# Attention pass of a graph network: the sums of the softmax weights become five more columns of the fp32 message matmuls

## The chip, the cores and the metric

One core of a Trainium2 chip runs the whole program. The metric is the device time of one execution in microseconds (us); less is better.

## What is computed

The graph has 12500 nodes of 64 features and 200000 edges, sorted by the node they go to (dst). Four layers follow each other, each with a residual and a layer normalisation. The change touches the first one, a graph attention layer with four heads:

```python
alpha = leaky_relu(a_src[src] + a_dst[dst], 0.2)          # one score per edge and head
alpha = exp(alpha - segment_max(alpha, dst)[dst])
denom = segment_sum(alpha, dst)
msg = h[src] * (alpha / denom[dst])[:, :, None]
out = segment_sum(msg, dst)
```

The kernel sums unnormalised messages and the weights alpha side by side and divides afterwards. In the same pass it sums the edge features (64 numbers per edge, used by the third layer) and counts the edges of each node, which is a sum of ones.

## The kernel before

The nodes lie in 98 tiles of 128. The edges lie in 392 groups of 512: 128 partitions with C = 4 edges each, and eight groups (SLOTS) make one round, written out in the program. Since the edges are sorted by dst, a group touches one tile, or two at a tile's border. A segment sum over a group and a tile is four matmuls, one for each c: the stationary operand is a 128 x 128 matrix of zeros and ones that says which edge goes to which node ("hot"), the moving operand the messages of 128 edges.

In the attention pass ("gat") a group's message row in the tile `msg` has MSGW = 320 fp32 columns: 4 heads x 64 message numbers (written by VectorE, line 1712) and 64 edge features (written by a DMA, line 1130, queue q10). These are summed by fp32 matmuls, line 844; the profile shows two records for each fp32 matmul, so eight for an aggregation. The four weights and a column of ones are summed apart, into columns 320 to 324 of the same PSUM bank, by bf16 matmuls (line 833): ScalarE's Exp writes the fp32 weight into `wparts[..., 0, :]` (line 1127), and its rest beyond the upper 16 bits is taken twice by VectorE, into `wparts[..., 1, :]` (line 1711) and `wparts[..., 2, :]` (line 1718). Line 833 multiplies the upper 16 bits of each part with the upper halves of the hot matrix: 4 x 3 matmuls of four or five columns, each with its own weight load. GATW = 325 is the width of the accumulator's rows in SBUF.

Each engine runs its own program through the same groups, and semaphores join them. For a group g:

- SyncE loads the indices (line 536) and the dst numbers (line 531). Index lists follow VectorE's progress (`slots_free`).
- GpSimd gathers 4 x 128 rows of the source table, 272 B each (line 671, queue q0).
- VectorE adds the scores (lines 1701 to 1706, `logit_ready`), makes the matrices that spread dst values over the edges of the next group (line 1683), waits for the weights, makes the messages (line 1712), and adds the sums of group g-1 to the accumulator when TensorE has finished them (line 1650). Where a group has a second tile it also makes that tile's hot matrix (line 1644).
- ScalarE takes the Exp (line 1127), issues the edge transfer (line 1130), and makes the first tile's hot matrix (lines 1135, 1138).
- TensorE sums group g-1's second tile where there is one, spreads the dst values of group g+1 (line 879), and then waits for the messages of g (`messages_ready`, line 898), for the hot matrix and for the edge transfer before it calls `aggregate`. Between these it issues fill matmuls on zeros (line 817).

After certain rounds (14 times in the pass) a block of 7 finished tiles is normalised and multiplied on (lines 1447, 729, 770 and others). When the pass has ended, other passes follow, which the change does not touch.

`messages_ready` is raised twice for a group, by line 1712 and by line 1718, and line 898 waits for `g * 2 + 2`. Ahead of line 1718 VectorE waits for the preceding additions (`first_acc`, which line 1659 waits for again) and for line 1711 (`weight_rest`). The order of each engine is the program's own; no planner stands between.

Of the kernel before, what the change touches and what calls it, by code (L numbers as in the profile page):

```python
# [11 lines left out]
ALU = mybir.AluOpType  # L12
ACT = mybir.ActivationFunctionType
X_AXIS = mybir.AxisListType.X

P = 128
N_NODES = 12500
N_EDGES = 200000
D = 64
H = 4  # L20
# [5 lines left out]
C = 4  # L26
# [13 lines left out]
MSGW = H * D + D  # L40
GATW = MSGW + H + 1
# [48 lines left out]
def build(nc, x, edge_attr, src_r, dst_r, dst_b, src_c, dst_c, w, out):  # L90
    ctx = ExitStack()
    with ctx:
# [3 lines left out]
        def sem(name):  # L96
            return ctx.enter_context(nc.semaphore(name))
# [58 lines left out]
        idx_loaded = [sem(f"idx_loaded_{s}") for s in range(SLOTS)]  # L156
        rows_free, rows_cut, messages_ready = sem("rows_free"), sem("rows_cut"), sem("messages_ready")
        hot_in, hot_distance = sem("hot_in"), sem("hot_distance")
        score_sum, score_leaky, weight_rest = sem("score_sum"), sem("score_leaky"), sem("weight_rest")
        dstb_free = sem("dstb_free")  # L160
        dstb_loaded = [sem(f"dstb_loaded_{s}") for s in range(2)]
        edges_loaded = [sem(f"edges_loaded_{s}") for s in range(SLOTS)]
# [65 lines left out]
        ONE = sb("ONE", [P, 1])  # L228
        dst_in = sb("dst_in", [P, 2, C])
        nodehot = gat_area(GE // 2, dt=BF16)  # L230
        msg = gat_area(2 * C * MSGW).rearrange("p (a c k) -> p a c k", a=2, c=C)

        wparts = gat_area(2 * C * 3 * (H + 1)).rearrange("p (a c q h) -> p a c q h", a=2, c=C, q=3)
        lg = gat_area(3 * C * H).rearrange("p (a c h) -> p a c h", a=3, c=C)
        old_x = gat_area(TB * D).rearrange("p (t d) -> p t d", t=TB)
        VALS_AT = ACC_AT - TILES * 3 * H
# [175 lines left out]
        def settle(eng):  # L412

            eng.sem_inc(waits_passed, 1)
# [360 lines left out]
        def _(pe):  # L775
# [43 lines left out]
            def pass_tensor(k):  # L819
# [6 lines left out]
                def aggregate(hot, s, done):  # L826

                    sums = ps_sums[hot]
                    if gat:
                        upper = upper_halves([*(onehots[:, q, :] for q in range(2)), onehot_rest_flat][hot])  # L830
                        for c in range(C):
                            for q in range(3):
                                pe.matmul(sums[:, MSGW:MSGW + (H if q else H + 1)], upper[:, c * P:(c + 1) * P],
                                          upper_halves(wparts[:, s % 2, c, q, 0:H if q else H + 1]),
                                          start=(c == 0 and q == 0), stop=(c == C - 1 and q == 2))
                    for c in range(C):
                        for q in range(parts):
                            if gat:
                                lhs, rhs = hots[hot][:, c, :], msg[:, s % 2, c, :]
                            elif parts == 1:  # L840
                                lhs, rhs = hots[hot][:, c, :], buf[:, s, c, 0:n]
                            else:
                                lhs, rhs = hots[hot][:, c, :], buf[:, s, c, q * n:(q + 1) * n]
                            last = pe.matmul(sums[:, 0:MSGW if gat else n], lhs, rhs, start=(c == 0 and q == 0), stop=(c == C - 1 and q == parts - 1))  # L844
                    last.then_inc(done, 1)

                def further_tile(prev):
# [38 lines left out]
                def one_round(i):  # L886
                    for s in range(SLOTS):
                        g = i * SLOTS + s
                        load_spans(pe, spans, s, g)
                        last = (s - 1) % SLOTS, *last_span(pe, spans, s)  # L890
                        second_tile(*last)
                        if gat:
                            expand(g + 1, *next_span(pe, spans, s))
                        further_tiles(*last)
                        if gat:

                            fill(6)
                            pe.wait_ge(messages_ready, g * 2 + 2)
                            settle(pe)
                            pe.wait_ge(ps["first_hot"], g + 2)  # L900
                            pe.wait_ge(edges_loaded[s], i * 16 + 16)
                        else:

                            pe.wait_ge(ps["gathered"][s], i * (16 * C) + (full_order[k] * ROUNDS + 1) * 16 * C)
                        settle(pe)
                        if not gat:
                            pe.wait_ge(ps["first_hot"], g + 1)
                            settle(pe)
                            pe.wait_ge(ps["first_acc"], g + 1)
                            settle(pe)  # L910
                        aggregate(s % 2, s, ps["first_agg"])
# [202 lines left out]
        def _(act):  # L1114
# [9 lines left out]
            def one_round(i):  # L1124
                for s in range(SLOTS):
                    act.wait_ge(logit_ready, i * SLOTS + (s + 2))
                    act.activation(wparts[:, s % 2, :, 0, 0:H], lg[:, 2, :, :], ACT.Exp).then_inc(weight_ready, 1)

                    g = i * SLOTS + s
                    act.dma_start(msg[:, s % 2, :, H * D:MSGW], edge_attr[bass.ds(g * GE, GE), :].rearrange("(p c) d -> p c d", c=C)).then_inc(edges_loaded[s], 16)  # L1130
                    act.wait_ge(passes[0]["first_hot"], g + 1)
                    settle(act)
                    act.wait_ge(hot_in, g + 1)
                    for c in range(C):
                        act.activation(distance[:, c * P:(c + 1) * P], COL[:, :], ACT.Abs, scale=-1.0,  # L1135
                                       bias=dst_in[:, s % 2, c:c + 1]).then_inc(hot_distance, 1)
                    act.wait_ge(hot_distance, g * C + C)
                    act.activation(onehots[:, s % 2, :], distance, ACT.Relu, scale=-1.0, bias=ONE[:, :]).then_inc(passes[0]["first_hot"], 1)
# [312 lines left out]
        def _(ve):  # L1451
# [183 lines left out]
            def pass_vector(k):  # L1635
# [50 lines left out]
                def one_round(i):  # L1686
                    for s in range(SLOTS):
# [3 lines left out]
                        if not gat:  # L1691
# [2 lines left out]
                            sum_last(s, g, *last_span(ve, spans, s))  # L1694
                            continue

                        weights = [wparts[:, s % 2, :, q, 0:H] for q in range(3)]
                        ve.wait_ge(expand_open, g + 1)
                        ve.sem_inc(dstb_free, 1)
                        ve.wait_ge(ps["gathered"][s], i * (16 * C) + 16 * C)  # L1700
# [7 lines left out]
                        spread_dst(i, s + 1, *next_span(ve, spans, s))  # L1708

                        ve.wait_ge(weight_ready, g + 1)  # L1710
                        ve.tensor_tensor(weights[1], weights[0], upper_halves(weights[0]), ALU.subtract).then_inc(weight_rest, 1)
                        ve.tensor_tensor(msg[:, s % 2, :, 0:H * D].rearrange("p c (h d) -> p c h d", h=H),
                                         buf[:, s, :, 0:D].unsqueeze(2).broadcast_to([P, C, H, D]),
                                         weights[0].unsqueeze(3).broadcast_to([P, C, H, D]), ALU.mult).then_inc(messages_ready, 1)
                        ve.wait_ge(ps["first_acc"], g + 1)
                        settle(ve)
                        ve.wait_ge(weight_rest, g + 1)
                        ve.tensor_tensor(weights[2], weights[1], upper_halves(weights[1]), ALU.subtract).then_inc(messages_ready, 1)
                        sum_last(s, g, *last_span(ve, spans, s))
                    ve.wait_ge(ps["first_acc"], i * SLOTS + (SLOTS + 1))  # L1720
                    settle(ve)
# [7 lines left out]
                if gat:  # L1729
# [3 lines left out]
                    step(ve.tensor_copy(acc[:, :, MSGW:MSGW + H], WSELF[:, :, :]))  # L1733
                    step(ve.memset(acc[:, :, H * D:MSGW], 0.0))
                    step(ve.memset(acc[:, :, GATW - 1:GATW], 0.0))
                    step(ve.memset(wparts[:, :, :, :, H:H + 1], 1.0))
                else:
                    step(ve.memset(acc, 0.0))
                for reg, value in ((rest, 0), (spans[3][0], 0), (spans[3][1], 1)):
# [360 lines left out]
```

## Time and profile before

| | |
|---|---|
| three runs | 10119.99, 10129.1, 10142.59 us; median 10129.1 us |
| span of the profiled execution | 10126.3 us (the page gives no other time of it) |
| attention pass in it | about 189 to 2960 us |
| busy in the span | TensorE 6982.7, VectorE 4777.3, GpSimd 4577.3, ScalarE 1864.3 us |
| mean granted TensorE clock | 0.840 of 2.4 GHz |

An engine's busy time says how long it had work, not that anything waited for it. The waits say who was late; the chain of work that ended last follows them back from the end, step by step, and a stretch that is on it is one that a change can shorten. TensorE's matmuls are pipelined, so a record's duration (start to modelled end) is longer than the distance to the next one.

### The profile page before, as it was taken

To read this page: it belongs to the slowest core of one execution; us is meant where nothing else is said; L and a number is where in the kernel's file an instruction comes from. 1 tells how busy PE (TensorE), PEld (TensorE's weight loads), DVE (VectorE), ACT (ScalarE), POOL (GpSimd) and SP (SyncE) were. 2 spreads that over 40 slices of the span, in tenths; PEclk is the share of its full clock that TensorE was granted. 3 is DMA by queue.
4 is the path that set the end of the run, shared out by engine and by line. 5 is a ranking of instruction groups with operands and counts; after the bars stand their busy time and mean duration, and the time that the engine had idled before them with its cause. 6 is when DMAs were issued, how large, how long until landed. Compare 5 with 4: busy or idle time off the path is not lost.

```text
span 10126.3 us, 269255 instructions
## 1 busy us (share of the span) xinstructions
PE 6982.7 (69%) x70494; PEld 5130.6 (51%) x70495; DVE 4777.3 (47%) x12912; ACT 1864.3 (18%) x3800; POOL 4577.3 (45%) x4467
## 2 busy tenths in 40 slices
PE   5888777787754666666777876675777455565677
PEld 4666656565541222112454545665676454454676
DVE  4555555554458877776444333333332332333344
ACT  2333333332220234553000000000000000000000
POOL 3777665554420000001763017442653765763764
PEclk9898888888877888999888987887888677777788
DMA  2444333333320112234555566665676677677676
GB/s 64 95 95 91 88 83 89 83 79 74 72 69 13 63 78 111 127 128 167 164 174 183 177 211 194 213 213 184 215 237 213 201 275 265 207 254 240 205 261 233
DMA packets 973408, 1566.58 MB, mean 155 GB/s; under 512 B 499841, under 2 KB 621441, under 8 KB 966402
## 3 DMA queue, kind: packets, MB, share of 16 engines
q1 hardware_dynamic: 485762, 1244.14, 35.5%
q0 software_dynamic: 150016, 196.43, 9.4%
q10 hardware_dynamic: 337280, 122.87, 4.7%
q14 instruction: 317, 2.60, 0.1%
q8 instruction: 33, 0.54, 0.0%
HBM read 1337.91 MB, written 225.00 MB: 154 GB/s over the span
## 4 chain that ended last, share of the span: by engine, by line
PE 36%; issue 21%; DVE 16%; DVEq 11%; POOL 10%; DMA 5%; ACT 1%; ACTq 0%; SPq 0%; POOLq 0%
PE ps_turn L997 15%; POOL ARENA L671 10%; PE ps_out L844 6%; PE ps_turn L952 4%; PE ps_pair L844 2%; DMA ARENA<-edge_attr 2%; DVE ARENA L1834 2%; DVE ARENA L1836 2%; PE ps_turn L817 2%; DMA ARENA<-counts 2%; DVEq L1841 1%; PE ps_pair L1019 1%; DVEq L466 1%; PE ps_pair L879 1%; DVE ARENA L1924 1%
## 5 line engine op out<-in xcount | busy, mean ns | idle before, releaser
L997 PE MATMUL ps_turn<-ARENA 128*128 128x192 bf16 (+2 forms) x28812 | 2789.3, 266 | 760.6 <-DVE DSUM L1987 347.0
L997 PEld LDWEIGHTS ps_turn<-ARENA 128*128 128x128 bf16 x28812 | 2353.9, 108 | 1206.1 <-issue 901.0
L671 POOL DMA_INDIRECT ARENA<-table_sage,idx x1920 | 1876.0, 977 | 1330.9 <-issue 985.7
L671 POOL DMA_INDIRECT ARENA<-table_gat,idx x1568 | 1740.9, 1110 | 1044.4 <-DMA idx<-src_r 537.1
L952 PE MATMUL ps_turn<-ARENA 128*128 128x392 bf16 (+1 forms) x4204 | 1064.6, 359 | 673.7 <-DVE ARENA L1836 376.5
L671 POOL DMA_INDIRECT ARENA<-table_dev,idx x480 | 473.2, 986 | 1665.2 <-ACT idx L1220 1520.6
L1834 DVE TENSOR_SCALAR ARENA<-ARENA 128x784 bf16<-128x784 f16 (+1 forms) x2102 | 1008.6, 480 | 358.4 <-issue 229.0
L952 PEld LDWEIGHTS ps_turn<-ARENA 128*128 128x128 bf16 (+1 forms) x4204 | 334.3, 101 | 1403.7 <-issue 1359.6
L671 POOL DMA_INDIRECT ARENA<-table_gine,idx x480 | 468.4, 976 | 908.0 <-issue 687.5
L1202 ACT ACTIVATE ARENA<-ps_turn 128x784 f32 x784 | 645.3, 823 | 1081.7 <-PE ps_turn L952 1080.9
L1987 DVE TENSOR_REDUCE DSUM<-ps_turn 128x64 f32<-128x192 f32 (+2 forms) x686 | 263.6, 384 | 1137.5 <-PE ps_turn L997 975.5
L817 PE MATMUL ps_turn<-ZEROS 128*128 128x128 bf16 x6762 | 571.3, 226 | 239.7 <-issue 185.3
L1914 DVE SCALAR_TENSOR_TENSOR ARENA<-DST,TBASE,COL 128x512 f32 x720 | 493.6, 747 | 512.8 <-issue 512.8
L817 PEld LDWEIGHTS ps_turn<-ZEROS 128*128 128x128 bf16 x6762 | 436.6, 101 | 375.0 <-issue 338.1
L1019 PE MATMUL ps_pair<-ARENA 128*128 128x64 bf16 (+2 forms) x8640 | 388.2, 209 | 313.2 <-DMA ARENA<-table_sage,idx 161.4
L844 PE MATMUL ps_out<-ARENA 128*128 128x320 f32 x1568 | 565.6, 513 | 0.0
L1220 ACT ACTIVATE idx<-ARENA 128x16 int32 x192 | 40.7, 215 | 2778.6 <-PE ps_turn L1041 2693.4
L1135 ACT ACTIVATE tmp<-COL,dst_in 128x128 bf16<-128x128 f32 x1568 | 501.1, 390 | 253.7 <-issue 253.7
L1019 PEld LDWEIGHTS ps_pair<-ARENA 128*128 128x128 bf16 x8640 | 363.6, 108 | 335.7 <-issue 333.0
L1836 DVE TENSOR_SCALAR ARENA<-ARENA 128x128 bf16<-128x128 f16 (+1 forms) x2102 | 521.3, 248 | 0.0
L844 PE MATMUL ps_pair<-ARENA 128*128 128x320 f32 x1568 | 509.0, 471 | 0.0
L1034 PE MATMUL ps_out<-ARENA,more_hots 128*128 128x64 bf16 (+2 forms) x3528 | 227.4, 216 | 388.5 <-issue 217.6
(303 smaller groups left out, 6737.4 us busy)
## 6 DMA issues: line engine op xcount, KB each, us to landing
ARENA<-counts SPq DMA_DIRECT2D x1764, 448.0 KB
counts<-ARENA SPq DMA_DIRECT2D x49, 3136.0 KB, 9.0
ARENA<-counts SPq DMA_DIRECT2D x588, 224.0 KB
ARENA<-dst_b SPq DMA_DIRECT2D x393, 256.0 KB
ARENA<-edge_attr ACTq DMA_DIRECT2D x392, 128.0 KB
ARENA<-table_sage,idx POOLq DMA_INDIRECT x1920
ARENA<-table_gat,idx POOLq DMA_INDIRECT x1568
nodes_dev<-table_rows ACTq DMA_DIRECT2D x14, 672.0 KB
```

What stands on the lines that cost most here:

```text
L671: pool.indirect_dma_start(ps["buf"][:, s, c, 0:ps["row"]], None, ps["table"][:, :], bass.IndirectOffsetOnAxis(idx[:, s, c:c + 1], 0)).then ...
L817: pe.matmul(ps_fill, ZERO[:, :], ZERO[:, :], start=True, stop=True)
L844: last = pe.matmul(sums[:, 0:MSGW if gat else n], lhs, rhs, start=(c == 0 and q == 0), stop=(c == C - 1 and q == parts - 1))
L952: last = pe.matmul(ps_turn[:, at:at + WIDE_ROW // 2], marks[:, 0:P], marks[:, P + q * (WIDE_ROW // 2):P + (q + 1) * (WIDE_ROW // 2)], star ...
L997: last = pe.matmul(ps_dense[half][:, 0:n], RING[:, b, :], XP[:, b, :], start=(b == PIECE_AT[pieces[0]]), stop=(j == pieces[-1] and b == PI ...
L1019: last = pe.matmul(ps_pair[:, (4 * h + q) * P:(4 * h + q) * P + n], tile_hots[:, ((4 * h + q) * C + c) * P:((4 * h + q) * C + c + 1) * P], ...
L1135: act.activation(distance[:, c * P:(c + 1) * P], COL[:, :], ACT.Abs, scale=-1.0, bias=dst_in[:, s % 2, c:c + 1]).then_inc(hot_distance, 1)
L1202: act.activation(to[:, :, c * CHUNK:(c + 1) * CHUNK].rearrange("p (q b) v -> p q b v", q=2), sums.rearrange("p q (b v) -> p q b v", v=CHUN ...
L1834: ve.tensor_scalar(marks[:, P:P + WIDE_ROW], IOTA16, BASES[:, bass.ds(q, 1)], KEY_pad[:, bass.ds(j, 1)], ALU.add, ALU.is_equal).then_inc(r ...
L1836: ve.tensor_scalar(marks[:, 0:P], COL16, AKEY_pad[:, bass.ds(j, 1)], None, ALU.is_equal).then_inc(ready, 1)
L1914: return ve.scalar_tensor_tensor(ring.rearrange("p (c v) -> p c v", c=C), DST[:, bass.ds(cols, C)].unsqueeze(2).broadcast_to([P, C, P]), T ...
L1987: ve.tensor_reduce(DSUM[:, half, 0:n], ps_dense[half][:, 0:3 * n].rearrange("p (q v) -> p v q", q=3), X_AXIS, ALU.add).then_inc(dense_read, 1)
```

## The change

The weights and the ones move into the message rows: a row of `msg` has 325 columns, Exp writes its four weights into columns 320 to 323, column 324 holds ones, and the fp32 matmul takes 325 columns. Line 833 and lines 1711 and 1718 go, with the tile `wparts`, the semaphore `weight_rest` and the second signal of `messages_ready`.

```diff
-        msg = gat_area(2 * C * MSGW).rearrange("p (a c k) -> p a c k", a=2, c=C)
-        wparts = gat_area(2 * C * 3 * (H + 1)).rearrange("p (a c q h) -> p a c q h", a=2, c=C, q=3)
+        msg = gat_area(2 * C * GATW).rearrange("p (a c k) -> p a c k", a=2, c=C)
...
                     sums = ps_sums[hot]
-                    if gat:
-                        upper = upper_halves([*(onehots[:, q, :] for q in range(2)), onehot_rest_flat][hot])
-                        for c in range(C):
-                            for q in range(3):
-                                pe.matmul(sums[:, MSGW:MSGW + (H if q else H + 1)], upper[:, c * P:(c + 1) * P],
-                                          upper_halves(wparts[:, s % 2, c, q, 0:H if q else H + 1]),
-                                          start=(c == 0 and q == 0), stop=(c == C - 1 and q == 2))
...
-                            last = pe.matmul(sums[:, 0:MSGW if gat else n], lhs, rhs, start=(c == 0 and q == 0), stop=(c == C - 1 and q == parts - 1))
+                            last = pe.matmul(sums[:, 0:n], lhs, rhs, start=(c == 0 and q == 0), stop=(c == C - 1 and q == parts - 1))
...
-                            pe.wait_ge(messages_ready, g * 2 + 2)
+                            pe.wait_ge(messages_ready, g + 1)
...
-                    act.activation(wparts[:, s % 2, :, 0, 0:H], lg[:, 2, :, :], ACT.Exp).then_inc(weight_ready, 1)
+                    act.activation(msg[:, s % 2, :, MSGW:MSGW + H], lg[:, 2, :, :], ACT.Exp).then_inc(weight_ready, 1)
...
-                        weights = [wparts[:, s % 2, :, q, 0:H] for q in range(3)]
+                        weights = msg[:, s % 2, :, MSGW:MSGW + H]
...
                         ve.wait_ge(weight_ready, g + 1)
-                        ve.tensor_tensor(weights[1], weights[0], upper_halves(weights[0]), ALU.subtract).then_inc(weight_rest, 1)
                         ve.tensor_tensor(msg[:, s % 2, :, 0:H * D].rearrange("p c (h d) -> p c h d", h=H),
                                          buf[:, s, :, 0:D].unsqueeze(2).broadcast_to([P, C, H, D]),
-                                         weights[0].unsqueeze(3).broadcast_to([P, C, H, D]), ALU.mult).then_inc(messages_ready, 1)
-                        ve.wait_ge(ps["first_acc"], g + 1)
-                        settle(ve)
-                        ve.wait_ge(weight_rest, g + 1)
-                        ve.tensor_tensor(weights[2], weights[1], upper_halves(weights[1]), ALU.subtract).then_inc(messages_ready, 1)
+                                         weights.unsqueeze(3).broadcast_to([P, C, H, D]), ALU.mult).then_inc(messages_ready, 1)
                         sum_last(s, g, *last_span(ve, spans, s))
...
-                    step(ve.memset(wparts[:, :, :, :, H:H + 1], 1.0))
+                    step(ve.memset(msg[:, :, :, GATW - 1:GATW], 1.0))
```

## Rows read from the trace of the kernel before

**Rows 1.** The page: its span, and busy time of each engine (part 1).

```profile
span 10126.3 us, 269255 instructions
PE 6982.7 (69%) x70494; PEld 5130.6 (51%) x70495; DVE 4777.3 (47%) x12912; ACT 1864.3 (18%) x3800; POOL 4577.3 (45%) x4467
```

**Rows 2.** Busy time by stretch: PE, PEld, DVE, ACT, POOL, clock, DMA share, GB/s.

```profile
189.00:1050.00 861.00, 730.76 (x7953) 548.30 (x7953) 459.59 (x1387) 332.36 (x895) 670.57 (x608) 0.89 0.43 94
1050.00:2960.00 1910.00, 1471.02 (x15702) 1110.90 (x15701) 964.45 (x2686) 624.12 (x1540) 1034.83 (x948) 0.86 0.36 80
```

**Rows 3.** Line 671, 189 to 1050 us: idle before it (us, times) by releaser.

```profile
  issue: 179.4, 584
  DMA idx<-src_r: 8.6, 15
```

**Rows 4.** Line 671, 1050 to 2960 us: idle before it (us, times).

```profile
  DMA idx<-src_r: 528.5, 107
```

**Rows 5.** The chain by line: first 300 to 800 us, then 1050 to 2960 us.

```profile
by line: POOL ARENA L671 46.2%; issue 21.6%; PE ps_out L844 10.1%; DMA ARENA<-edge_attr 4.7%; DMA ARENA<-table_gat,idx 2.3%; PE ps_turn L817 1.8%; DVEq L425 1.6%; PE ps_pair L879 1.4%; PE ps_out L833 1.4%; PE ps_pair L844 1.4%; DVE ARENA L1
...
by line: PE ps_out L844 25.1%; issue 15.3%; PE ps_pair L844 10.2%; PE ps_turn L817 8.1%; DMA ARENA<-edge_attr 7.8%; PE ps_pair L879 4.2%; PE ps_out L833 3.4%; DVEq L425 2.6%; DVE ARENA L1650 2.1%; PE ps_pair L770 2.0%; PE ps_pair L833 1.6%;
```

**Rows 6.** The chain in order of time, 2000 to 2100 us: start, us, what.

```profile
2019.80 0.40 PE ps_turn L817 x6
2020.20 0.44 PE ps_out L833 x12
2020.65 2.26 PE ps_out L844 x8
2022.91 0.28 PE ps_out L833 x12
...
2032.06 2.83 DMA ARENA<-edge_attr
...
2058.84 4.47 PE ps_out L844 x8
```

**Rows 7.** Groups by line, 1050 to 2960 us: xcount | busy us, mean ns | idle.

```profile
L844 PE MATMUL ps_out<-ARENA 128*128 128x320 f32 x969 | 348.2, 511 | 0.0
L844 PE MATMUL ps_pair<-ARENA 128*128 128x320 f32 x976 | 322.8, 479 | 0.0
...
L844 PE MATMUL ps_out<-ARENA,tmp 128*128 128x320 f32 x656 | 220.9, 485 | 0.0
...
L844 PEld LDWEIGHTS ps_out<-ARENA 128*128 128x128 f32 x968 | 205.0, 223 | 78.3 <-issue 34.4
...
L833 PE MATMUL ps_out<-ARENA 128*128 128x4 bf16 (+1 forms) x1452 | 54.6, 166 | 23.0 <-DMA ARENA<-edge_attr 19.1 <-issue 2.6 <-ACT ARENA L1138 0.6
L833 PE MATMUL ps_pair<-ARENA 128*128 128x4 bf16 (+1 forms) x1464 | 54.2, 165 | 18.7 <-DMA ARENA<-edge_attr 15.6 <-issue 1.9 <-ACT ARENA L1138 0.2
...
L833 PEld LDWEIGHTS ps_out<-ARENA 128*128 128x128 bf16 x1452 | 47.8, 98 | 36.0 <-issue 30.8
...
L833 PE MATMUL ps_out<-ARENA,tmp 128*128 128x4 bf16 (+1 forms) x984 | 37.2, 166 | 138.4 <-issue 107.1 <-DVE tmp L1644 31.3
```

**Rows 8.** Instructions in order of time, VectorE in one group: start, us, what.

```profile
1491.48 0.17 DVE L1711 TENSOR_TENSOR ARENA<-ARENA 128x16 f32<-128x16 f32 x1
1491.56 1.22 DVE L1712 TENSOR_TENSOR ARENA<-ARENA 128x1024 f32<-128x1024 f32 x1
...
1492.70 0.17 DVE L1718 TENSOR_TENSOR ARENA<-ARENA 128x16 f32<-128x16 f32 x1
1492.78 0.49 DVE L1650 TENSOR_TENSOR ARENA<-ARENA,ps_pair 128x325 f32 x1
```

**Rows 9.** DMA, 1050 to 2960 us: queues (packets, MB, share), one issue line.

```profile
q10 hardware_dynamic: 162864, 53.89, 11.3%
q0 software_dynamic: 30370, 33.10, 10.7%
...
ARENA<-edge_attr ACTq DMA_DIRECT2D x242, 128.0 KB
```

More of the change, by code:

```diff
@@ L158, in build @@
         hot_in, hot_distance = sem("hot_in"), sem("hot_distance")
-        score_sum, score_leaky, weight_rest = sem("score_sum"), sem("score_leaky"), sem("weight_rest")
+        score_sum, score_leaky = sem("score_sum"), sem("score_leaky")
         dstb_free = sem("dstb_free")
```

## The prediction

> **What bounds the kernel now.** I read the page first, then the busy time by stage, then the waits of the gather line, then the chain of work that ended last, and only then single instructions. The page gives one execution of 10126.3 us, in which no engine is busy for more than 69% [rows 1]; this says that the limit has to be looked for stage by stage. The page has no time of the execution beside that span. The median of the runs shown is 10129.1 us, 2.8 us more, and I put the sum against the span and add it to the median.
>
> The code that changes runs only in the attention pass, from about 189 us to 2960 us. The two stages of it [rows 2] look alike in busy time (VectorE about half, TensorE 77 to 85%), but differ in what the gathers on GpSimd wait for. Up to 1050 us, 608 gathers are separated by 179.4 us of plain issue time over 584 gaps, 0.31 us each, and by only 8.6 us of waiting for an index list [rows 3]: GpSimd works without a break, 670.6 + 179.4 = 850 of 861 us. From 1050 us on it waits 528.5 us for index lists, which are reloaded only as VectorE finishes groups [rows 4]. So I call the stages A (gathers bound) and B (the chain through TensorE, VectorE and the edge transfer bounds). The chain says the same [rows 5]: from 300 to 800 us line 671 on GpSimd is 46.2% of it, and with its issue time most of the rest; in B that line is not among the leading entries, line 844 (the fp32 message matmuls) is 25.1 + 10.2%, line 833 (the bf16 matmuls of the weight parts) 3.4 + 1.6%, the edge transfer 7.8%.
>
> In order of time [rows 6] a stretch of B reads: 0.40 us of fills, 0.44 us of line 833, 2.26 us of line 844, then the next tile's 0.28 us of line 833 straight behind. Each piece of line 833 stands on the chain ahead of its eight fp32 records. The 0.28 us is 12 matmuls flowing; the 0.44 us holds about 0.16 us more, the time of one matmul through the array (166 ns each [rows 7]), which the first fp32 matmul will pay in its place.
>
> **The change part by part.**
>
> *Line 833 goes.* In B it ran (1452 + 1464 + 984) / 12 = 325 times, one for each aggregation of a tile [rows 7]. The same rows give line 844: 348.2 + 322.8 + 220.9 = 891.9 us, 2.74 us for one. The chain holds 35.3% of 1910 us = 674 us of line 844, so 674 / 2.74 = 246 of the 325 aggregations lie on it. At 0.28 us each that is 246 x 0.28 = **69 us saved**. Line 833's own share, 5.0% of 1910 = 95.5 us, is the upper end (it holds the 0.16 us that stays).
>
> *Five more columns in line 844* (325 for 320). No row shows an fp32 matmul of 325 columns. The eight records take time in proportion to the columns streamed: 5 / 320 of 674 us = **10.5 us lost**. Below, nothing; above, twice that if an odd width costs as much again. I take the proportion.
>
> *The first fp32 weight load* now stands behind the waits in place of a bf16 one. A load lasts 223 ns in place of 98 ns on the mean [rows 7], so 0 to 0.12 us more where TensorE had waited: on the 50 or so chain pieces behind an edge transfer (7.8% of 1910 us = 149 us, 2.83 us for the one in rows 6, some longer) 0 to 6 us. With nothing nearer to either end I take the middle, **3 us lost**.
>
> *Two small VectorE operations go*, lines 1711 and 1718. Each lasts 0.17 us but delays the next by 0.08 us only: 1711 starts at 1491.48 and 1712 at 1491.56; 1718 starts at 1492.70 and the addition at 1492.78 [rows 8]. That is 0.16 us for each of 242 groups in B (as many edge transfers [rows 9]), 39 us if all of it counted. But the message is not what TensorE waits for: what its rows name as the releaser of line 833 in B is the edge transfer, ScalarE's hot matrix or line 1644, never 1718 [rows 7]. The two operations are on the path at a round's end, where VectorE finishes its group, adds and loops: 242 / 8 = 30 rounds, at 0.16 us plus up to 0.1 us for the dropped waits: **8 us saved** (0 to 39). The wait for the messages falls from two signals for each group to one and is added nowhere; nothing new is queued behind it.
>
> *The weights are written into the message rows, and the rows grow from 320 to 325 floats.* The Exp and the product keep their shapes, and the memset of the ones is one instruction as before: no cost, in the same place. The Exp is released by the same logits as the edge transfer, which already writes the same rows, so no wait is added. But the edge transfer's 512 pieces of 256 B then land 1300 B apart and no longer at multiples of 256 B. The queue that carries it, q10, used 11.3% of 16 x 1910 us = 3453 us for 162864 packets, 21 ns each. The gathers, q0, land rows of 272 B at places that are no multiples of 256 B either: 10.7% = 3270 us for 33.10 MB / 272 B = 121700 rows, 27 ns each [rows 9]. So between 0 and 6 ns a piece, and with 512 / 16 = 32 pieces on each DMA engine, 0 to 0.18 us later landing. On the 50 chain pieces the latter is 9 us, on every second group (121; two groups are in flight) 22 us. I take **9 us lost**.
> The Trainium skill (DMA: Bandwidth & Descriptors, How a descriptor splits into AXI transactions) speaks against the change here: a transaction has to start at a 256 B boundary, so a shifted piece of 256 B takes two in place of one. It is stated of reads, and no run here shows a shifted edge piece. By that rule most or all of the sum would be given back (R1).
>
> *The granted clock.* Behind a pause at a round's end an aggregation takes 4.47 us, twice the 2.26 us of others [rows 6]: the lower of the clock's two levels, 1.2 for 2.4 GHz. There the dropped work is dropped at the low clock, but the fp32 work that takes its place runs at the low clock too, so about half of the 0.28 us is left. With one such case a round (30) and one a block (12 of the 14 lie in B and have groups behind them) that is 42 x 0.14 = **6 us lost**.
>
> Sum in B: 69 + 8 - 10.5 - 3 - 9 - 6 = about 49 us. Stage A: 0, since the gathers hide it; if they were not there it would cost as in B. Behind the pass nothing changes. What is late next is the edge transfer: where TensorE comes 0.25 us earlier, it meets a landing about 3 us behind its logits.
>
> Forecast: 10129.1 - 49 = 10080 us.
>
> **The rivals.**
>
> *R1, the edge transfer takes the place of line 833* (the other side). Place: between the logits and line 844 in B. For: it is already 7.8% of the chain, and every group whose TensorE path shortens comes nearer to it. Against: the gathers' shifted rows are only 6 ns dearer. (The doubling is what the Trainium skill's rule above would make of it.) Without my 9 us the sum is 58 us; with every second group on it (121), a landing later by 0.48 us gives all back and one later by 0.64 us makes it slower by over 20 us. Pieces twice as dear, 32 x 21 ns = 0.67 us later, give 10105 us (50 of them on the chain) to 10152 us (121). At 1 us later the time is 10129.1 - 58 + 121 = 10192 us.
>
> *R2, the clock falls more often.* Each aggregation that turns from 2.26 to 4.47 us costs 2.2 us; 22 more of them (of 242 groups) take the 49 us back: 10129 us. For: the granted clock in B is only 0.86 [rows 2] and line 833 is work that goes. Against: all fills stay, and no pause of TensorE grows by more than 0.3 us.
>
> *R3, the gathers bound more of the pass than stage A*, because a faster chain uses up its lead between blocks. The 528.5 us of waiting [rows 4] is against it: at the forecast there are still over 470 us of it. Half of the gain would go: 10105 us at worst.
>
> *R4, everything counts:* all 325 aggregations at 0.28 - 0.035 us and all 39 us of VectorE: 80 + 39 = 119 us, 10010 us. It needs an edge transfer that never binds, against 7.8% of the chain.
>
> That the change does not do what it says has one form here: the fp32 matmuls being split at 325 columns. Then line 844 would show more than eight records; that would be R2's size or worse, and I give it no chance of its own.
>
> **How the numbers follow.** Forecast (savings of 21 to 90 us) 0.68, R1 0.11 (0.06 of it slower, 0.05 back to no change), R2 0.07 (no change), R3 0.06 (faster), R4 0.08. Faster by over 0.2% (20 us, about what a measurement of this kernel can tell from no change): 0.68 + 0.06 + 0.08 = 0.82; within 0.2%: 0.05 + 0.07 = 0.12; slower: 0.06. The range reaches down into R4 (10015 us) and up into the cases of no change (10122 us).
>
> **What would show it.** In the profile after: line 833 gone; line 844's records longer by 4 to 7 ns warm; still eight for each aggregation; lines 1711 and 1718 gone; the pass to end about 50 us earlier, with the gathers up to 1050 us unmoved; GpSimd's wait for index lists in B smaller by about the gain; the edge transfer's chain share above 7.8%. I would be wrong if the edge transfer's share rose to 12% or more (R1), if the granted clock in B fell below 0.84 (R2), or if the gain began in stage A.

## The result, and the profile after

| | before | after |
|---|---|---|
| median of 4 runs (us) | 10132.81 (10119.99 to 10142.59) | 9955.94 (9953.91 to 9975.0) |
| ratio, 95% interval | | 0.9833 [0.982, 0.9845] |
| span of the profiled execution | 10126.3 | 9973.2 |

The time fell by 177 us; 49 us were forecast, and 9955.94 us lies below the stated range (10015 to 10122 us). The profiled execution after is the slowest of its four (9975.0 us), the one before lies 4 us below its median: between the two traces 153 us are to be found.

The page after, its span, its busy times and the instruction queue in its list of DMA queues (packets, MB, share). Rows 1 answer to the first two lines; the page before has 317 packets in the third.

```profile
span 9973.2 us, 256024 instructions
PE 6819.8 (68%) x64638; PEld 4958.0 (50%) x64639; DVE 4705.4 (47%) x12128; ACT 1865.0 (19%) x3800; POOL 4559.2 (46%) x4467
...
q14 instruction: 287, 2.35, 0.1%
```

The fp32 matmuls of line 844 are line 836 after, the gathers line 670. Of the aggregations that end each group, first and last start and durations, before and then after:

```profile
L844 PE MATMUL ps_pair<-ARENA x1568: 432/433/882, 195.1 to 2958.4; 128*128 128x320 f32 x196
```

```profile
L836 PE MATMUL ps_pair<-ARENA x1568: 434/437/882, 194.4 to 2850.4; 128*128 128x325 f32 x196
```

From the first to the last: 2763.3 us before, 2656.0 after. So 107 us were won in the attention pass, and the stretch behind it, which the change does not touch, shrank too: 10126.3 - 2958.4 = 7167.9 us before, 9973.2 - 2850.4 = 7122.8 after, 45 us. I call these two lengths "pass" and "behind" from here on.

The pass by stretch, with the columns of [rows 2]; its end now lies at 2851 us.

```profile
189.00:1050.00 861.00, 699.58 (x6169) 507.65 (x6169) 448.25 (x1124) 341.88 (x912) 670.16 (x622) 0.89 0.44 96
1050.00:2851.00 1801.00, 1332.59 (x11619) 982.11 (x11619) 902.11 (x2162) 614.29 (x1520) 1011.30 (x932) 0.87 0.37 83
```

Against [rows 2], 622 gathers in place of 608 fit into stage A: 14 at 861 / 608 = 1.42 us are 20 us. (In the trace, VectorE's first instruction on group 152 comes 904 us after that on group 0 before, and 872 us after: 32 us of the 107 are won by then. Two further pairs of the runs below, e4 against e3 and e7 against e6, show 17 us each.) So stage A, which I had put at nothing, gave 17 to 32 us.

What line 670 waited for in 189 to 1050 us, and then in 1050 to 2850 us [rows 3, 4]:

```profile
  issue: 181.8, 596
...
  DMA idx<-src_r: 413.8, 109
```

The wait for index lists in B fell from 528.5 to 413.8 us. It is still a quarter of the stage, so over most of B the gathers are not what is late.

The chain by line, 300 to 800 us and 1050 to 2850 us [rows 5]:

```profile
by line: POOL ARENA L670 42.8%; issue 22.1%; PE ps_out L836 10.2%; DMA ARENA<-edge_attr 5.4%; DMA ARENA<-table_gat,idx 3.3%; PE ps_turn L816 2.2%; PE ps_pair L836 2.2%; PE ps_pair L871 1.7%; DVEq L424 1.5%; DVE ARENA L1642 1.1%; DVE dst_in 
...
by line: PE ps_out L836 24.6%; issue 17.3%; DMA ARENA<-edge_attr 12.5%; PE ps_pair L836 8.3%; PE ps_turn L816 6.4%; PE ps_pair L871 4.0%; DVE ARENA L1642 2.8%; DVEq L424 2.8%; PE ps_pair L769 1.5%; DVE ARENA L1675 1.5%; DVE dst_in L1694 1.4
```

In stage A the gathers hold 42.8% and not all: 10.2 + 2.2% pass through line 836. A reader of [rows 5] could have seen it: 10.1 + 1.4% for line 844 and 1.4% for line 833 stood there before. GpSimd's pauses in the stage hardly changed; what changed most in this pair is the gathers themselves, 670.56 us for 608 before and 670.16 us for 622 after, 1.10 and 1.08 us each. In the pairs e4 to e3 and e7 to e6 shorter gathers make up less than half of the 17 us. In B the edge transfer's share went from 7.8 to 12.5%.

The groups of line 836 in B [rows 7]:

```profile
L836 PE MATMUL ps_out<-ARENA 128*128 128x325 f32 x960 | 341.4, 505 | 29.1 <-DMA ARENA<-edge_attr 28.4 <-ACT ARENA L1130 0.4
L836 PE MATMUL ps_pair<-ARENA 128*128 128x325 f32 x960 | 296.8, 452 | 30.5 <-DMA ARENA<-edge_attr 30.0 <-ACT ARENA L1130 0.3
L836 PE MATMUL ps_out<-ARENA,tmp 128*128 128x325 f32 x656 | 222.2, 486 | 141.3 <-issue 107.4 <-DVE tmp L1636 33.8
```

860.4 us for (960 + 960 + 656) / 8 = 322 aggregations are 2.67 us each, against 2.74 us before, although a warm record has grown by 4 ns. In the trace, aggregations of over 3 us fell from 96 to 73: fewer ran at the lower clock. Summed over the pass, aggregations took 165 us more than at their median of 2.40 us before, and 125 us more than at their median of 2.43 us after.

**The 45 us behind the pass.** The rows differ most in one pass, the third layer's, about 6000 to 6950 us. VectorE there runs its steps in a loop of the program, with a branch at its end (line 2027). Its chain in order of time before:

```profile
6306.20 0.23 DVE ARENA L1924
6306.87 6.23 issue
6313.20 0.31 DVEq L478
6314.18 0.08 DVEq L1382
6314.31 0.64 DVE tmp L1382
6315.03 3.07 issue
6318.11 0.64 DVE tmp L1383
```

and at the same place after (lines 1374 and 1375 are 1382 and 1383 before):

```profile
6210.52 0.23 DVE ARENA L1911
6211.18 0.24 issue
6211.52 0.31 DVEq L477
6212.60 0.64 DVE tmp L1374
6213.38 0.64 DVE tmp L1375
```

Two stalls of 6.23 and 3.07 us, in which VectorE waits for nothing that the profile shows, are gone. The first stands behind the branch of line 2027 each of the six times that the loop starts again (2.97 to 6.46 us in the trace), the second inside the loop. In 5800 to 7000 us the idle time before lines 1382 and 1383 is, before:

```profile
  issue: 53.1, 12
...
  issue: 17.3, 6
```

and before line 1374 after, with nothing but 0.2 us before line 1375:

```profile
  issue: 22.2, 12
```

53.1 + 17.3 - 22.2 = 48 us, the size of what was won. The queue that hints at why is q14, "instruction": the kernel before moved 32 packets of 8192 B over it in 6000 to 6900 us, the kernel after 5.

```profile
q14 instruction: 32, 0.26, 0.1%
```

```profile
q14 instruction: 5, 0.04, 0.0%
```

I take it that VectorE's instructions are fetched in such pieces. The change takes 3 instructions a group (two subtractions, one wait; VectorE's records in the trace fall from 57368 to 56192, 3 for each of 392 groups) from the eight groups of VectorE's round loop (353 to 329 instructions by the program), so all later code of VectorE lies 24 instructions earlier. The loop of the third layer (291 instructions by the program) would then have been fetched anew on its steps before, and be kept after. That is a theory about where code lies; the experiments test it.

### The profile page after: what moved, and what is told of

Same layout as the page of the kernel before. It is cut to its first block, busy times and chain, and to the rows that moved or that the text cites. A ratio compares the mean times of both kernels' runs of the same rounds, so it can differ in the third digit from the quotient of the medians.

```text
span 9973.2 us, 256024 instructions
## 1 busy us (share of the span) xinstructions
PE 6819.8 (68%) x64638; PEld 4958.0 (50%) x64639; DVE 4705.4 (47%) x12128; ACT 1865.0 (19%) x3800; POOL 4559.2 (46%) x4467
## 4 chain that ended last, share of the span: by engine, by line
PE 34%; issue 21%; DVE 16%; DVEq 11%; POOL 10%; DMA 6%; ACT 1%; SPq 0%; ACTq 0%; POOLq 0%
PE ps_turn L989 15%; POOL ARENA L670 10%; PE ps_out L836 6%; PE ps_turn L944 5%; DMA ARENA<-edge_attr 3%; DVE ARENA L1821 2%; DMA ARENA<-counts 2%; PE ps_pair L836 2%; DVE ARENA L1823 2%; PE ps_turn L816 1%; PE ps_pair L1011 1%; DVEq L465 1%; PE ps_pair L871 1%; DVE ARENA L1911 1%; DVEq L1828 1%
## 5 line engine op out<-in xcount | busy, mean ns | idle before, releaser
L670 POOL DMA_INDIRECT ARENA<-table_gat,idx x1568 | 1717.0, 1095 | 965.2 <-issue 456.8
L836 PE MATMUL ps_out<-ARENA 128*128 128x325 f32 x1568 | 560.7, 507 | 55.4 <-DMA ARENA<-edge_attr 49.6
L836 PE MATMUL ps_pair<-ARENA 128*128 128x325 f32 x1568 | 487.8, 454 | 43.9 <-DMA ARENA<-edge_attr 39.7
L1901 DVE SCALAR_TENSOR_TENSOR more_hots<-DST,TBASE,COL 128x512 f32 x294 | 221.1, 752 | 578.4 <-issue 578.4
```

The source lines that it names most:

```text
L670: pool.indirect_dma_start(ps["buf"][:, s, c, 0:ps["row"]], None, ps["table"][:, :], bass.IndirectOffsetOnAxis(idx[:, s, c:c + 1], 0)).then ...
L836: last = pe.matmul(sums[:, 0:n], lhs, rhs, start=(c == 0 and q == 0), stop=(c == C - 1 and q == parts - 1))
L1901: return ve.scalar_tensor_tensor(ring.rearrange("p (c v) -> p c v", c=C), DST[:, bass.ds(cols, C)].unsqueeze(2).broadcast_to([P, C, P]), T ...
```

## The experiments

The first theory: the pass gains by the removed work (matmuls and VectorE's subtractions, each on its own), and the stretch behind it by the place of VectorE's code. The rival: VectorE's stretch behind the pass is shorter because something of the pass (a transfer, a clock) reaches into it. All runs, with "pass" and "behind" read from each run's own profile as above; q14 is the page's.

| run | median us (range) | ratio to before | pass | behind | q14 |
|---|---|---|---|---|---|
| before | 10132.81 | 1 | 2763.3 | 7167.9 | 317 |
| after | 9955.94 | 0.9833 | 2656.0 | 7122.8 | 287 |
| e1_keep_matmuls | 10062.66 (10054.1 to 10068.4) | 0.9939 [0.9922, 0.9955] | 2750.7 | 7111.0 | 287 |
| e2_keep_vector | 10049.08 (10037.03 to 10057.5) | 0.9919 [0.9903, 0.9936] | 2689.6 | 7174.0 | 318 |
| e3_pad_vector | 10008.53 (10007.79 to 10016.92) | 0.9886 [0.987, 0.9903] | 2657.4 | 7158.8 | 318 |
| e4_pad_before | 10079.48 (10072.27 to 10086.75) | 0.9952 [0.9935, 0.9969] | 2759.5 | 7128.4 | 289 |
| e6_fit | 9865.94 (9849.7 to 9872.14) | 0.9749 [0.9733, 0.9766] | 2542.7 | 7112.9 | 100 |
| e7_fit_before | 9972.83 (9964.0 to 9991.12) | 0.9859 [0.9842, 0.9875] | 2642.7 | 7131.1 | 100 |
| e8_wide350 | 9990.85 (9978.6 to 9997.52) | 0.9873 [0.9856, 0.9889] | 2690.8 | 7100.2 | 287 |
| f1_first_kept | 9862.7 (9860.03 to 9875.44) | 0.974 [0.972, 0.976] | 2560.2 | 7108.1 | 100 |
| f2_last_kept | 9864.77 (9857.33 to 9883.66) | 0.9745 [0.9723, 0.9767] | 2554.2 | 7109.2 | 100 |
| f3_both_kept | 9895.75 (9887.88 to 9905.46) | 0.9773 [0.9752, 0.9793] | 2580.8 | 7114.7 | 100 |
| f4_matmuls_kept | 9952.57 (9941.15 to 9963.71) | 0.983 [0.981, 0.9849] | 2625.9 | 7121.0 | 100 |
| f5_rows325 | 9979.33 (9976.17 to 9980.85) | 0.9857 [0.984, 0.9873] | 2659.9 | 7127.0 | 101 |

The runs were made in five sets (before and after; e1 to e4; e6 to e8; f1 to f4; f5), with the kernel before in each. Its medians lie between 10122.56 and 10132.81 us, so a difference between runs of different sets is good to about 10 us; e7 to e6 lie in one set, and so do f1 to f4. "Pass" and "behind" are of one execution each; that of e6 (9849.7 us) lies 16 us below its median.

**Each removed part put back (e1, e2).** e1 is the kernel after with the twelve bf16 matmuls of each aggregation, into PSUM columns that nobody reads:

```diff
+                    if gat:
+                        upper = upper_halves([*(onehots[:, q, :] for q in range(2)), onehot_rest_flat][hot])
+                        for c in range(C):
+                            for q in range(3):
+                                pe.matmul(sums[:, GATW + 3:GATW + 3 + (H if q else H + 1)], upper[:, c * P:(c + 1) * P], ...
```

> The changed kernel with the twelve bf16 matmuls for each aggregation put back, into PSUM columns 328 to 332 that nobody reads; VectorE's two operations stay out. Theory 1 (in the attention pass TensorE's matmuls were the price): the pass ends about 75 us later than in the changed kernel (2851 us there, 2959 us before), near 2925 us, and the whole takes about 10030 us. Rival (VectorE's two operations and their waits were the price): the pass ends within 25 us of 2851 us, the whole below 9985 us. Theory 2 (the 45 us gained behind the pass come from VectorE's shorter program, which lies otherwise in its instruction buffer): the gine pass stays as fast as in the changed kernel.

e2 is the kernel after with both subtractions, their waits and the second signal:

```diff
+                        ve.tensor_tensor(rests[1], weights, upper_halves(weights), ALU.subtract).then_inc(weight_rest, 1)
...
+                        ve.wait_ge(ps["first_acc"], g + 1)
+                        settle(ve)
+                        ve.wait_ge(weight_rest, g + 1)
+                        ve.tensor_tensor(rests[2], rests[1], upper_halves(rests[1]), ALU.subtract).then_inc(messages_ready, 1)
```

> The changed kernel with VectorE's two subtractions, their waits and the second signal put back, results unused; the bf16 matmuls stay out. Theory 1 (matmuls): the pass ends 10 to 30 us later than 2851 us. Rival (VectorE): 75 us later or more. Theory 2 (place of VectorE's program): its program has the length of the kernel before, so the gine pass loses its gain too, about 45 us behind the pass; the whole about 10020 us. Against theory 2 (the gain behind the pass has another cause, of TensorE or of the memory): the stretch behind the pass stays at 7122 us.

The matmuls are worth 107 us by the medians, more than the 75 us expected, and the pass is 95 us longer with them; behind it nothing is lost. The VectorE part is worth 93 us, but only 34 us of it lie in the pass: behind it the time is back at 7174 us. That the loss behind the pass comes with VectorE's instructions and not with the matmuls fits the place of the code, and leaves the rival, something that the two subtractions do.

**The place of the code alone (e3, e4).** e3 is the kernel after with 24 increments of an unused semaphore on VectorE, once, between the pass and the code behind it; e4 the kernel before with 104 such, so that its later code lies 128 instructions from where the kernel after has it, by the theory one piece of 8192 B.

```diff
             pass_vector(0)
+            for _ in range(24):
+                settle(ve)
             build_vector()
```

> The changed kernel with 24 increments of an unused semaphore on VectorE between the attention pass and the next stage, executed once: they take the place of the 3 x 8 instructions that the change removes from VectorE's round, so that all later code lies where it lay before. Theory 2: the pass ends at 2851 us as in the changed kernel, and the stretch behind it takes about 7167 us in place of 7122 us; the whole about 10003 us. Rival: nothing beyond 3 us changes, about 9957 us.

> The kernel before with 104 such increments at the same place: 128 - 24, so that VectorE's later code lies, within pages of 8192 bytes (128 instructions of 64 bytes, the size of the packets of the instruction queue), as in the changed kernel. Theory 2 with pages: the pass ends at 2959 us, the stretch behind it takes about 7125 us, the whole 10085 us. Rival (not the place in a page, or not VectorE's program): 10130 to 10140 us.

24 instructions that do nothing cost 53 us; 104 that do nothing save the kernel before about 44 us (10123.28 us was its median beside them). The stretch behind the pass is 7158.8 us in e3 and 7128.4 in e4, and the pass moves by 1.4 and 3.8 us only. The idle time before line 1374 in e3 (52.4), before line 1375 in e3 (17.5), then before line 1382 in e4:

```profile
  issue: 52.4, 12
...
  issue: 17.5, 6
```

```profile
  issue: 21.9, 12
```

and q14 in 6000 to 6900 us, e3, then e4:

```profile
q14 instruction: 35, 0.29, 0.1%
```

```profile
q14 instruction: 3, 0.02, 0.0%
```

So the 45 us behind the pass are the place of the code, both ways: 36 us lost in e3 and 40 us won in e4 in the traces, 53 and 44 us by the medians. The rival falls, since the pass is unchanged in both. Over all runs "behind" falls into two groups: 7158.8 to 7174.0 us (before, e2, e3) and 7100.2 to 7131.1 us (the others).

**The round loop too (e6, e7).** The kernel after still fetches 287 packets, most of them in the attention pass. If its round loop is fetched anew each round, the rounds' ends should show it. There the chain of the kernel after reads:

```profile
1402.13 0.49 DVE ARENA L1642
1402.87 3.10 issue
1405.98 0.20 DVEq L501
1406.21 1.07 DVEq L424
1407.50 0.86 issue
1408.45 0.14 DVE ARENA L1693
```

e6 is the kernel after with 40 idle instructions ahead of the pass and 88 behind it (128 in all, 8192 B, so that the code behind keeps its place; the 40 move the round loop so that it lies in three pieces of 8192 B, where I took it to be kept), e7 the kernel before with 29 and 75.

```diff
+            for _ in range(40):
+                settle(ve)
             pass_vector(0)
+            for _ in range(88):
+                settle(ve)
             build_vector()
```

> The changed kernel with 40 increments of an unused semaphore on VectorE ahead of the attention pass and 88 behind it, each executed once. VectorE's round loop has 329 instructions (2.6 pages of 128); the 40 shift it so that it spans three pages in place of four, if the stay of the gine loop in three pages (291 instructions) has the cause that is supposed; the 88 leave all later code at the places of the changed kernel. Theory 2: the roughly 4 us in which VectorE fetches at each of 49 round ends go; where gathers bound (up to 1050 us) little is gained, behind that 30 rounds x 3 to 4 us, so the pass ends 70 to 130 us earlier than 2851 us and the total is 9830 to 9890 us; instruction packets fall by 150 or more. Rival (the round's stall is no fetch, or the buffer is smaller): 9956 us within 10 us.

> The kernel before, its round loop of 353 instructions shifted into three pages by 29 such increments ahead of the attention pass, and 75 behind it so that the gine loop lies as in the changed kernel. Theory 2: its pass ends 70 to 130 us earlier than 2959 us and the total is 9950 to 10010 us; against the shifted changed kernel of this call the change is then worth its matmuls and VectorE operations alone, 80 to 130 us. Rival: 10080 us, as with the shift of the gine loop alone.

A round's end in e6:

```profile
1359.26 0.49 DVE ARENA L1642
1360.01 0.24 issue
1360.25 0.20 DVEq L501
1360.49 1.07 DVEq L424
1362.12 0.23 DVE dst_in L1694
```

and the instruction queue of its whole page:

```profile
q14 instruction: 100, 0.82, 0.0%
```

The pause of 3.10 us is 0.24 us here. Counted over the pass, VectorE stops for 2.7 to 3.3 us behind the round loop's branch 35 times in the kernel before (line 502, 103 us) and 35 times in the kernel after (line 501, 104 us), and never in e6 and e7. The pauses behind the branch of the loop of blocks around it (line 498 before, 497 after; 13 or 14, 38 to 56 us) are left in all four. e6 takes 9865.94 us, 90 us less than the kernel after: it beats both kernels, with the same arithmetic. e7 takes 107 us less than e4. The kernel before had both losses, the one after that of the round loop alone, by nothing but the number of instructions ahead of each loop.

**What the change is worth when neither loop is fetched again on its turns (e6, e7, f1 to f4).** e7 to e6 is the change without the place of code: 107 us by the medians, and 2642.7 to 2542.7 us in the pass. Of the 177 us, 70 are thus owed to the place; 44 to 53 of them lie behind the pass. The remaining 17 to 26 us are not placed: the round loop's pauses are the same in both kernels, and differences between sets are good to 10 us only. e7's pass:

```profile
L844 PE MATMUL ps_pair<-ARENA x1568: 432/433/883, 188.4 to 2831.1; 128*128 128x320 f32 x196
```

Parts put back into e6, with the idle instructions ahead and behind adjusted so that both loops stay in such a place (q14 shows 100 packets in each): f1 the first subtraction, f2 the second with its wait and its signal, f3 both, f4 the bf16 matmuls.

```diff
+                        ve.tensor_tensor(rests[1], weights, upper_halves(weights), ALU.subtract)
...
+                        ve.wait_ge(ps["first_acc"], g + 1)
+                        settle(ve)
+                        ve.tensor_tensor(rests[2], weights, upper_halves(weights), ALU.subtract).then_inc(messages_ready, 1)
```

(the first line is f1, the others f2; f3 has both as in e2, f4 the lines of e1.)

> The changed kernel, shifted as the one that took 9866 us (all of VectorE's loops in three pages), with only the first of the two subtractions put back, ahead of the multiplication; its result is not used. My prediction priced it at 0.08 us for each round end, some 3 us in all. Theory (it lies between the last matrix of dst values and the messages, on the path of every group whose two tiles make VectorE late): 10 to 25 us slower than 9866 us. Rival (the price is in the second one and its waits): below 8 us slower.

> The same with only the second subtraction, its wait for the earlier additions and the second signal of the messages put back. Theory (the first is the price): below 10 us slower than 9866 us. Rival (the second signal comes after the multiplication and so delays TensorE, and the addition behind it): 15 to 35 us slower.

> The same with both put back, bf16 matmuls out. If the two prices add: 20 to 45 us slower than 9866 us. The kernel before in this placement took 9973 us, so matmuls less five columns would be worth the other 60 to 85 us.

> The changed kernel, shifted as the one that took 9866 us, with the twelve bf16 matmuls of each aggregation put back into columns that nobody reads. Theory (matmuls are the larger part): 75 to 110 us slower than 9866 us, and 20 to 25 more aggregations at the low clock, as in the unshifted kernels (98 over 3 us with the matmuls, 73 without). Rival (the number of low-clock aggregations has to do with the place of the code): no more of them than 65.

The matmuls cost 87 us, nearly all of it in B (82 us from group 152 on by the trace). First and last start of line 843 (836 in e6) in f4, 2625.9 us apart, and in e6, 2542.7 us:

```profile
L843 PE MATMUL ps_pair<-ARENA x1568: 434/437/890, 192.4 to 2818.3; 128*128 128x325 f32 x196
```

```profile
L836 PE MATMUL ps_pair<-ARENA x1568: 433/437/882, 192.3 to 2735.0; 128*128 128x325 f32 x196
```

These 87 us are not only the time in which the twelve matmuls flow. f4 has 76 aggregations of over 3 us and e6 has 60: 16 more, where the theory said 20 to 25 and the rival no more than 65 in all, so f4 bears out the theory's direction with a smaller number. In f4 the aggregations take 35 us more above their median than in e6, and 48 us more in e1 than in the kernel after. How much of this lies on the chain, and so how the 87 us are shared between the flow and the clock, is not shown.

Both subtractions cost 30 us (38 in the pass, of which part is e6's fast profiled execution). One alone costs 17 or 11 us in the profiled pass and nothing in the medians: how the 30 us are shared between them is not settled. 87 + 30, less the 7 us of the next run, are 110 us, and e7 to e6 is 107: the parts add up within the noise.

**Wider rows (e8).** The kernel after with 350 columns in line 836, the message rows and the ones.

```diff
-                            last = pe.matmul(sums[:, 0:n], lhs, rhs, ...
+                            last = pe.matmul(sums[:, 0:350 if gat else n], lhs, rhs, ...
```

> The changed kernel with fp32 matmuls of 350 columns in place of 325 (25 more columns of ones, not read). If the five columns cost what they stream: eight records x 2 x 25 / 2.4 GHz = 0.167 us for each aggregation, of which about two thirds lie on the chain: the pass ends 35 to 60 us later, the total is 9990 to 10020 us, and five columns cost 7 to 12 us. Rival (hidden behind the edge transfer): below 15 us later.

```profile
L836 PE MATMUL ps_pair<-ARENA x1568: 454/457/922, 185.8 to 2876.6; 128*128 128x350 f32 x196
```

25 more columns add 20 ns to a warm record and 35 us to the time (34.8 to the pass), so five add about 7 us. The odd width as such costs nothing more in the record: 5 columns add 4 ns to it, 25 add 20.

**The shifted edge pieces (f5).** e7 with rows 325 floats apart and nothing else changed: line 844 still takes 320 columns.

```diff
-        msg = gat_area(2 * C * MSGW).rearrange("p (a c k) -> p a c k", a=2, c=C)
+        msg = gat_area(2 * C * GATW).rearrange("p (a c k) -> p a c k", a=2, c=C)[:, :, :, 0:MSGW]
```

> The kernel before, shifted as the one that took 9973 us, with its message rows 325 floats apart in place of 320 and nothing else changed: the edge transfer's pieces of 256 bytes no longer start at multiples of 256 bytes, the matmuls stay 320 columns wide. Theory (a shifted piece costs nothing): 9973 us within 10 us, landing about 2.8 us behind the issue as before. Rival (each piece takes two transactions in place of one): landing up to 0.6 us later, 30 us or more slower.

6.5 us more than e7, with ranges that overlap; its profiled pass is 17 us longer than that of e7, whose profiled execution lies under its median. In the traces, a piece of 256 B of the edge transfer takes 17.9 ns before and 18.06 ns after, 17.93 ns in both e7 and f5, and the median from issue to landing is 2.88 us in e7 and 2.85 in f5: the dearer piece of R1 isn't there. What the shift costs, between nothing and 17 us, is not settled; it is not the 33 to 81 us that R1 gave to pieces twice as dear. f5 tests it where line 833 is still there and the transfer is late less often. The opposite, e5, rows 384 floats apart in the kernel after, which would put the pieces back at multiples of 256 B, gave no result.

## Why the prediction was wrong, point by point

The sign was right, and the main term had the right place; the time lay outside the range. The step that failed first is **"Behind the pass nothing changes"**: a term put at nothing without a look. By e3 and e4, 44 to 53 us of the 177 lie there, none of it from work that the change removes, but from where VectorE's later code lies. The idle "issue" before VectorE's loop and q14's 32 packets stood in the trace of before; I had not looked behind the pass, and I took instructions that go for time that goes, not for a shift of all later code. To see this would not have been enough: with both loops free of such pauses the removed work itself is worth 107 us (e7 to e6) where the sum said 49, so the terms inside the pass were mis-sized too, as follows.

- **Line 833, 69 us, with first fp32 weight load (3 lost) and clock (6 lost):** f4 and e1 put the bf16 matmuls back with their weight loads and what they do to the clock, so they measure the three terms together: 60 us by the sum, 87 us in f4 and 78 us from group 152 on in e1 (by the trace). The clock went the other way than forecast: aggregations of over 3 us fell from 96 to 73 (89 to 60 from e7 to e6, 98 in e1, 76 in f4), and the granted clock in B rose from 0.86 to 0.87. That line 833 itself is worth near 69 us is therefore not shown; part of the 87 may be the clock. On the chain in B line 844 fell from 674 to 593 us (32.9% of 1800), although each record grew. The weight load was not measured by itself.
- **"Stage A: 0":** wrong by 17 to 32 us. The gathers were back to back in [rows 3], and yet the chain of [rows 5] passed 10% and more through TensorE in that stage, and a gather's own duration was not fixed (1.10 us before, 1.08 us after). A busy engine is neither an unbroken chain nor a constant one. Why the gathers got shorter is not shown.
- **VectorE, 8 us:** the term was mis-sized. Both together give 30 us where the loops are not fetched again (34 to 38 in the pass), near the upper end of 39 us that I named. I counted round ends only. Why they matter inside a round is not shown: gathers last 10 to 17 ns longer on the mean with the subtractions, but not in e7, so that contention with GpSimd was neither shown nor excluded.
- **Five columns, 10.5 us:** about 7 us by e8. The proportion holds for the warm record (4 ns for five columns); the 3.5 us between the two are within the noise.
- **Edge transfer, 9 us:** 87 + 30 - 7 = 110 us against the 107 of e7 to e6 leave 3 us for it, f5 shows 6.5; neither is clear of noise. Its 21 ns a piece was the mean over all of q10's packets; the edge pieces take 17.9 ns.
- **R1** fell as a price. The sign by which I would have been wrong, an edge transfer share of 12% or more, came true (12.5%) with the time far below the forecast: the transfer is what is late next, at an unchanged duration. (So did "if the gain began in stage A".) A share of the chain says who is late, not who became dearer. The rule of the Trainium skill that stood beside R1 (DMA: Bandwidth & Descriptors, How a descriptor splits into AXI transactions) speaks of reads; for these writes 17.9 and 18.06 ns show no doubled price.
- **R2** fell by the clock rows, **R3** by the 413.8 us of waiting that are left. **R4**, "everything counts", 119 us, was nearest for the pass (107 us), in part by luck: it too had nothing behind the pass and nothing in stage A, and its condition, an edge transfer that never binds, was not met (12.5%).

## What to carry to other kernels

In a program with loops, removing or adding instructions on an engine moves all its later code, and a loop can start or stop being fetched anew on every turn; look for "issue" pauses of some microseconds at loop ends and for the instruction queue's packets in the stretch, before and after, also in stages that the change does not touch. To tell the worth of an edit from the place of code, put idle instructions in until the loops of both kernels show no such pauses, and compare there; here that also gave 90 us for nothing. And price a removed piece of a chain in all stages through which the chain passes, however busy another engine is there.

## What the runs showed of the hardware that was not expected

- A loop of 291 instructions of VectorE shows no such stall in one place, and 6.23 + 3.07 us in a step 24 instructions further on; q14 moved 31 to 35 packets of 8192 B against 3 to 5. A shift by 128 instructions in all (e4) brought the stall-free time back. The round loop of 329 to 353 instructions loses 3.10 us at a round's end in one place and 0.24 us in another.
- The Trainium skill (Runtime: NRT & Kernel Launch, Instruction fetch mechanics) says that a taken branch whose target is not in the small window of instructions kept costs a fetch before the engine goes on. The pauses of 6.23 and 3.10 us behind the loops' branches agree; the 3.07 us lie inside the loop, where there is no taken branch in the rows. That section of the Trainium skill gives the window as two lines of 16 KiB; the runs show packets of 8192 B and that the place decides, but not how long the window is.
- Fewer matmuls did not lower the clock: 70494 - 64638 = 5856 matmuls less [rows 1], and the granted clock in B is 0.87 against 0.86. With the bf16 matmuls put back more aggregations ran at the lower clock (98 against 73 in e1, 76 against 60 in f4). Why is open.
